# Unread TensorE products in three waits of a one-layer language-model tower

## What was changed

A helper `keep_busy` issues matmuls whose results nobody reads. It is called at three places of TensorE's program: ahead of the first transpose of the normalized tile 0 (10 matmuls of 512 columns, once the first two pieces of Wq's high part are there), at the end of the step of tile 0 (15 of the same, after the transposes of tile 1), and ahead of the output projection (32 matmuls of 256 columns). They write PSUM banks that hold nothing at that time. The other engines' programs are as before.

```diff
+            def keep_busy(dst, w, n):
+
+                for _ in range(n):
+                    pe.matmul(dst, w[:, 0:P], w, start=True, stop=True)
+
...
                 if not last_t:
                     xt(t + 2, 1 - r)
+                if first:
+                    e.wait_ge(idx_ready, 1)
+                    keep_busy(bank(TB), wh[:, 0, 0, 0:512], 15)
                 if not first:
...
             pe.transpose(bank(TB)[:, 0:NT], id_rows_f, ident[0:NT, 0:NT]).then_inc(ids_turned, 1)
+            e.wait_ge(wh_ready, 2)
+            keep_busy(VB[:, 0, :], wh[:, 0, 0, 0:512], 10)
             xt(1, 0)
             tiles(step)
...
             e.wait_ge(wp_split, 2)
+            keep_busy(bank(0)[:, 0:C], wph[:, 0, :], 32)
             e.wait_ge(att_over, 1)
             for t in range(NT):
```

## The program it belongs to

```python
h = tok(x, tables)                      # two gathered rows of 128 per token, side by side
h = h + attn(layernorm(h), Wq, Wk, Wv, Wproj, ...)
h = h + ffn(layernorm(h), ...)          # three cycles of a four-layer coupling net

# attn, T = 2048, H = 16, D = 64
q = rmsnorm(x @ Wq); k = rmsnorm(x @ Wk); v = x @ Wv
bias = -dist * omega_eff * softplus(k . u_n / 8)    # causal
y = softmax(q k^T / 8 + bias) @ v
return y @ Wproj
```

## Baseline

| quantity | before |
|---|---|
| median of three runs | 1028.66 us |
| profiled execution, its own time | 1028.67 us |
| its span in the trace | 1026.9 us |
| PE busy | 963.0 us (94%) |
| DVE / ACT / POOL busy | 874.1 / 671.8 / 595.2 us |
| mean granted clock over the span | 0.981 |
| granted clock, 18 to 34 us, each 2 us | 1.00 |
| 34 to 36 us / 36 to 42 us / 42 to 44 us | 0.85 / 0.50 / 0.95 |
| 872 to 874 us / 874 to 876 us | 1.00 / 0.77 |
| 876 to 880 us / 880 to 882 us / 882 to 884 us | 0.50 / 0.53 / 1.00 |
| PE busy of 10 us, at 50, 60, 70, 80, 90 us | 9.73, 10.00, 9.73, 9.73, 9.73 us |
| PE busy of 10 us, at 890, 900, 910 us | 10.00, 10.00, 10.00 us |

### Profiler output for the unedited kernel

The page is one execution under the profiler, slowest core; times in us unless marked ns, Lnnn a source line. Parts: engine busy times, 40 slices in busy tenths (PEclk is TensorE's granted clock), DMA queues, the critical chain, the costliest instruction groups (busy, mean ns, idle before and its releaser), DMA issues.

```text
span 1026.9 us, 21109 instructions
## 1 busy us (share of the span) xinstructions
PE 963.0 (94%) x7705; PEld 585.2 (57%) x7705; DVE 874.1 (85%) x1697; ACT 671.8 (65%) x1144; POOL 595.2 (58%) x547
## 2 busy tenths in 40 slices
PE   2899999969999999999999999999999999898996
PEld 1678777734545445445445455544544555896664
DVE  6788899897998899899799789789799786685898
ACT  4577777745666666666666766666666677566883
POOL 5788897644655655754755655755656657202453
PEclk9899999998999999999999999999999999899997
DMA  4244445495024015013212302402401100100002
GB/s 167 78 150 138 134 146 163 155 258 122 16 63 111 17 43 126 22 42 101 47 38 79 74 22 65 104 22 63 105 22 52 48 2 1 25 1 1 2 1 82
DMA packets 89806, 74.61 MB, mean 73 GB/s; under 512 B 7256, under 2 KB 85064, under 8 KB 89704
## 3 DMA queue, kind: packets, MB, share of 16 engines
q1 hardware_dynamic: 87591, 69.07, 23.9%
q0 software_dynamic: 1536, 2.11, 0.8%
q10 hardware_dynamic: 576, 2.10, 0.6%
HBM read 46.64 MB, written 27.61 MB: 72 GB/s over the span
## 4 chain that ended last, share of the span: by engine, by line
PE 59%; DVE 16%; issue 10%; POOL 8%; ACT 4%; DMA 2%; SPq 1%; POOLq 0%; ACTq 0%; DVEq 0%
PE PS L1190 19%; PE PS L1171 10%; PE PS L1225 9%; PE PS L1230 9%; PE PS L1292 4%; DVE acc L443 3%; DVE mxp L1516 3%; PE PS L1202 3%; POOL KT L737 2%; DVE PS L1513 2%; PE PS L1320 1%; POOL E L629 1%; POOL E L622 1%; POOL E L623 1%; PE PS L1228 1%
## 5 line engine op out<-in xcount | busy, mean ns | idle before, releaser
L964 ACT ACTIVATE PB<-PS,bts 128x512 f32<-128x512 f32 (+3 forms) x640 | 382.1, 621 | 169.6 <-PE PS L1230 157.2
L443 POOL TENSOR_TENSOR acc<-acc,PB 128x512 f32<-128x512 f32 (+3 forms) x304 | 330.0, 1097 | 147.5 <-ACT PB L964 142.9
L1516 DVE TENSOR_REDUCE mxp<-PS 128x1 f32<-128x512 f32 x384 | 257.2, 685 | 67.1 <-PE PS L1171 66.9
L1190 PE MATMUL PS<-PB,V 128*64 128x512 f32 (+3 forms) x1280 | 288.9, 529 | 0.0
L1171 PE MATMUL PS<-A,BM 128*64 128x512 f16 (+3 forms) x1280 | 227.5, 355 | 10.0 <-DVE mxp L1516 5.8
L1225 PE MATMUL PS<-B,A 128*64 128x512 f16 (+3 forms) x1280 | 229.1, 348 | 1.5 <-DVE mxp L1516 1.2
L1230 PE MATMUL PS<-B,A 128*64 128x512 f16 (+3 forms) x1280 | 229.2, 348 | 0.0
L443 DVE TENSOR_TENSOR acc<-acc,PB 128x512 f32<-128x512 f32 (+1 forms) x208 | 174.7, 840 | 6.0 <-ACT PB L964 5.5
L1225 PEld LDWEIGHTS PS<-B,A 128*64 128x64 f16 x1280 | 78.5, 110 | 93.3 <-issue 54.7
L1513 DVE CUSTOM_DVE_ANT_0 PS<-PS,mask_m 128x128 f32<-128x128 f32 (+3 forms) x256 | 123.4, 492 | 0.8 <-PE PS L1171 0.7
L1230 PEld LDWEIGHTS PS<-B,A 128*64 128x64 f16 x1280 | 77.3, 110 | 69.4 <-issue 40.3
(11 more groups left out here) (208 smaller groups left out, 1408.4 us busy)
## 6 DMA issues: line engine op xcount, KB each, us to landing
v_d<-VS SPq DMA_DIRECT2D x16, 512.0 KB, 3.2
qT_d<-STQ SPq DMA_DIRECT2D x8, 1024.0 KB, 5.4
kT_d<-STK SPq DMA_DIRECT2D x8, 1024.0 KB, 7.5
B<-qT_d SPq DMA_DIRECT2D x32, 256.0 KB, 4.7
A<-kT_d SPq DMA_DIRECT2D x32, 256.0 KB, 2.8
V<-v_d SPq DMA_DIRECT2D x32, 256.0 KB, 3.6
BM<-qT_d SPq DMA_DIRECT2D x32, 128.0 KB, 4.8
B<-qT_d SPq DMA_DIRECT2D x32, 128.0 KB, 3.6
```

Of the source, the lines that this page charges most:

```text
L443: eng.tensor_tensor(dst, dst, src, ALU.add).then_inc(added(iv, k, hd)[0], 1)
L964: a.activation(PB[:, unit % P_RING, c0:], s_bank(unit)[:, c0:], ACT.Exp, bias=bts[:, par, hd, s_:s_ + 1], scale=0.125).then_inc(exp_done, 1)
L1190: last = pe.matmul(o_bank(b)[rows, c0:], V[:, j, rows], PB[:, (2 * k + hd) % P_RING, c0:], start=j == 0, stop=j == block_tiles(b) - 1)
L1516: v.tensor_reduce(to, src, AX.X, ALU.max).then_inc(mx_read, 1)
```

## A guess before measuring

The prediction took TensorE, first waiting for others and then running at half its clock, to bound the kernel where the change acts. Its terms were 2.6 + 2.6 - 0.6 = 4.6 us, or 1024.0 us, range 1021.3 to 1027.0.

## Measured

The edit hardly moved the run time (-0.19%).

The changed kernel took 1027.0 us (median of 20 runs, 1024.13 to 1028.36) against 1028.97 us before (20 runs, 1026.58 to 1030.93), a ratio of 0.9981 with a 95% interval of 0.9974 to 0.9988: a gain of 1.2 to 2.7 us, where 4.6 us were forecast.

A forecast was written before the change was run, and what follows sets the result against it.

The forecast's parts named there:

- the first stage's 2.6 us: Between tiles 0 and 1: 12 to 13 matmuls at 0.44 less 0.23 us give back about 2.6 us.
- 0.6 us in all: First stage: allowance taken off for gain lost to GpSimd's gathers and VectorE, which run close behind TensorE.
- its way to a small gain: First stage: VectorE and GpSimd take the first gain back whole, leaving 1026.5 us; no separate chance given.
- both groups fit inside their waits: Ahead of tile 1, 15 products fill some 3.5 of 4.25 us; ahead of the projection, 32 fill 3.5 to 4.5 of 4.54.
- the engines that were to run dry: First stage, 36 to 42 us: VectorE and ScalarE run dry while TensorE's granted clock is 0.50.
- the ten products ahead of tile 0: Before the transpose at 19.30 us: give nothing, leaving a pause of some 6 us; tile 0 ends ahead of the value weights.
- the projection's term: Output projection, tile 0: 24 matmuls take half of 5.26 us at full clock, giving back about 2.6 us.
- the rest go through to the end: After both waits: TensorE is 97 to 100% busy in both stages, so most of the gain should reach the end.

## Review

### Why the prediction missed: the mechanism held, the gain was mis-sized

**The measured outcome and its main cause.** The change was forecast to gain 4.6 us (1024.0 us, with a range from 1021.3 to 1027.0), and gained 1.97 us: 1027.0 us against 1028.97 us. The time lies at the upper edge of that range, and the gain is under half of the forecast. The step that failed is the size of what reaches the end: of the first stage's 2.6 us only 1.42 us reached VectorE, and of the 3.77 us won there and in the projection 2.0 us were lost again by the end of the feed-forward net's first layer, where the prediction took off 0.6 us in all. The whole measured gain that can be told from zero comes from the output projection: with the 32 products ahead of it alone the kernel took 1027.86 us against 1029.40 us (ratio 0.9984, 0.9975 to 0.9994), with the 15 between tiles 0 and 1 alone 1028.87 us (1.0002, 0.9992 to 1.0012), and with the 10 ahead of tile 0 alone 1029.32 us (1.0001, 0.9992 to 1.0010). Its cause is the clock: tile 0 of the projection runs at a granted clock of 1.00 instead of 0.50 and takes 2.93 instead of 5.26 us. The prediction had named, as its way to a small gain, that VectorE and GpSimd take the first stage's gain back whole, and the measured time is nearer to that (1026.5 us as it stands there; 1028.66 less 2.6 is 1026.1 us) than to its forecast.

**Right: the clock stays up and the products cost nothing.** The prediction said that both groups fit inside their waits. They ended 0.81 and 0.53 us before them, and matmuls of 512 columns started 0.23 instead of 0.43 us apart at once. (The prediction has 0.44 us from 13 starts; 14 starts stand between 36.93 and 42.44 us, the first step is 0.56 us and the others are 0.42 to 0.43 us. Its 2.6 us hardly change by it.) Of the engines that were to run dry in the kernel before, VectorE was busy 1.96, 1.36 and 0.00 us of each 2 us from 36 to 42 us, and ScalarE 1.19, 1.27 and 0.37 us: VectorE did so only towards the end.

**Right: the ten products ahead of tile 0 are worth nothing.** They ended 5.15 us before the first transpose (the prediction had some 6 us), and tile 0 still started at 0.43 us a matmul. TensorE then waited for the value weights all the same, 0.86 us with the whole change (0.36 us before).

**Mis-sized: the term of the first stage, 2.6 us less an allowance of 0.6 us.** TensorE did finish tile 1's keys about that much sooner (the matmuls after them start at 41.86 instead of 44.96 us, 3.10 us, of which 0.65 us is a head start that isn't the change's and 2.45 us the change's), but VectorE gained only 1.42 us. ScalarE's program has a copy of tile 0's keys ahead of the squares of tile 1's queries, and that copy waits for GpSimd (2.38 us of waiting, until 41.02 us). With the copy moved behind the squares of the queries VectorE gained 2.46 us, and the kernel took 1026.31 us against 1029.40 us (ratio 0.9968, 0.9957 to 0.9979). Before the change the copy ended at 42.69 us, 0.3 us after TensorE had ended the queries (42.37 us), so that it cost next to nothing then. The prediction had named GpSimd and VectorE as followers of TensorE (busy 9.24 and 7.62 us of the 10 us from 30 to 40 us in the kernel before), and had missed the order inside ScalarE.

**Mis-sized: the projection's term, also 2.6 us.** It took half of 5.26 us as tile 0's time at full clock. The tile took 2.93 us (24 matmuls 0.12 us apart), so 2.33 to 2.35 us were gained there, 0.3 us less.

**Missed: what the later stages take back.** The prediction let the rest go through to the end because TensorE is 97 to 100% busy. Two places took some of it back. First, GpSimd's split of the feed-forward weights starts when a load lands that is issued from the end of the attention on, so it doesn't move with the projection's gain. Coming earlier, VectorE's subtraction for the projection met it and took 2.14 instead of 1.28 us; VectorE lost 0.54 us over four tiles. With the split put off until the 15th tile the subtraction took 1.23 us, nothing was lost there, and the kernel took 1025.75 us against 1028.71 us (ratio 0.9971, 0.9959 to 0.9983). With the products between tiles 0 and 1 alone, VectorE lost 0.82 us at the same place, more than half of the 1.45 us that they had won. But these products change nothing between the end of the attention and the split. What differed was the load: GpSimd waited 10.63 us for it in that trace, and 11.79 us in the trace of the kernel before, where the two engines hardly met. So it is not shown that the products caused these 0.82 us, nor that the kernel before is usually free of them. In the trace of the whole change VectorE's subtraction, started at 885.07 us, ended 1.09 us after GpSimd's own had ended at 886.12 us.

Second, the clock falls again, to 0.50, at the feed-forward net's first layer, around pauses of 1.47 and 1.84 us that no product fills. It did so before as well, but in each of the four traces that had the projection's products and nothing at this place the layer took 5.25 or 5.26 us, and 4.19 to 4.43 us in the three without them. With the whole change 0.89 us of VectorE's lead were gone. With 24 more products in those pauses the clock stayed at 1.00, the layer took 3.09 us and the kernel 1024.36 us against 1028.71 us (ratio 0.9967, 0.9954 to 0.9979).

**The sum.** By the two traces: 1.42 won, 0.59 lost up to the end of the attention, 2.35 won, 0.54 and 0.89 lost, which leaves 1.75 us; the timed runs say 1.97 us (1.2 to 2.7). The 0.65 us by which the profiled execution was ahead of tile 1 is not the change's: all six experiments show 0.31 to 0.60 us there, the one with only the projection's products among them, and in each trace ScalarE's wait for a small load at the start ended earlier by the same time within 0.03 us.

**Open.** The 0.59 us lost up to the end of the attention were not isolated. Two of the experiments run the same program up to there, and lost 0.44 us (the split put off) and nothing (the net's pauses filled); with only the ten useless products 0.51 us went in the same stretch. So it differs from execution to execution, and is not shown to be the change's. Why the clock falls earlier, or stays down longer, at the net's first layer once the projection runs at full clock was not settled either; only that it did so in four traces of four, and what it costs. At tile 0 of the first stage, where no run kept the clock up, the matmuls came at the slow rate (0.43 us apart) for 3.1 to 5.7 us depending on the trace, so one trace of a kernel says little on such a length. How the copy's new place, the late split and the filled pauses do without the rest of the change was not run.

### What to carry to other kernels

Unread products in a wait held TensorE's clock at 1.00 where they ended 0.53 and 0.81 us before the wait did; where they ended 5.15 and 5.39 us before it they held nothing (0.43 us a matmul). What they are worth is read from the engine that comes next, not from TensorE: look in its program for an operation that waits for a third engine and ends just about when TensorE used to; here it was the new wait (ScalarE's copy, 0.3 us behind TensorE before, which then waited 2.38 us for GpSimd). And when a stage moves earlier, list what doesn't move with it (here the loads issued ahead of the stage, and the work behind them), and look at every later pause for the clock falling again (here 1.47 and 1.84 us ahead of the net's first layer).

### What was not expected of the hardware

- Around a pause of 1.47 us and one of 1.84 us, with 0.44 us of transposes between them, the clock fell, though TensorE had been busy right up to them (2.00 us of each 2 us from 888 to 924 us with the whole change, the clock 1.00 at the end of it); 3.3 us of pauses cost 2.2 us of first-layer time (5.26 against 3.09 us). With the whole change it was down by 928 us (the two lines below), when the second pause, from 927.51 to 929.35 us, had hardly begun. In the kernel before, with the same two pauses, it was 1.00 until 933 us and 0.55 from 933 to 934 us, when the layer's first products were already running.

```profile
927.00:928.00 1.00, 0.44 (x2) 0.20 (x2) 0.50 (x3) 0.81 (x8) 0.00 (x0) 0.97 0.00 0
928.00:929.00 1.00, 0.00 (x0) 0.00 (x0) 0.28 (x1) 1.00 (x4) 0.00 (x0) 0.50 0.00 0
```

- A subtraction of 1024 columns on VectorE took 2.14 us beside GpSimd's subtraction and 1.23 us alone. Where VectorE's came first, with the products between tiles 0 and 1 alone, GpSimd's took 2.13 instead of 1.29 us, and VectorE's operation after that 1.17 instead of 0.41 us:

```profile
884.73 1.37 DVE L1594 TENSOR_TENSOR OL<-OT,OH 128x1024 fp32r<-128x1024 f32 x1
...
885.10 2.13 POOL L791 TENSOR_TENSOR w1l<-w,w1h 128x512 fp32r<-128x512 f32 x1
...
886.21 1.17 DVE L1589 TENSOR_SCALAR X<-E,mvb,lrb 128x256 f32<-128x256 f32 x1
```
